# A two-layer graph-attention kernel: reordered beginning, x loaded later among the adjacency chunks, unread identity products on TensorE, and the last two residual blocks of the first layer shared over three engines

## The diff under test

- `w0` is loaded first on SyncE's queue (it was first on ScalarE's); of `x`, the first part comes behind chunk 0 (it was behind chunk 1), and the other three come behind chunks 4, 7 and 10 (they were behind chunks 2, 4 and 6).
- The preparation is rearranged: broadcast views of the vectors stand in for copied wide ones, the product of `b0` goes over a column of its own, the two rows of `u0` are made and kept apart, and of the first factor row the second half goes over a ScalarE copy and a GpSimd instruction.
- `keep_busy` issues products of the identity with itself into a buffer that nobody reads (15 in all: 4, 1, 1, 4 and 5) at five places of TensorE's preparation. `turn_mask(1)` moves from before the first products to behind the third of them.
- For blocks 6 and 7, `add_rows` is replaced: VectorE makes `empty`, `den` and `recip` (`divide_late`), ScalarE scales the mean row and the aggregate (`scale_late`), GpSimd adds both to the residual (`fill_late`, `add_late`), and VectorE takes the moments (`moments_late`). VectorE's places for divide, moments, shift and score are tiles 5, 10, 13, 17 and 9, 15, 18, 23 of segment 4, where `add_rows`, shift and score stood at 7, 10, 17 and 13, 16, 23.

```diff
+            sp.dma_start(w0_sb, w0).then_inc(w0_loaded, 16)
             for b in range(BLOCKS):
                 sp.dma_start(flat(feat[:, K * b:K * b + K, :]), feat_v[b]).then_inc(feat_loaded[b], 16)
             load_chunk(0)
-            load_chunk(1)
             load_x(0)
-            load_chunk(2)
-            load_x(1)
-            for n in range(3, CHUNKS):
+            for n in range(1, CHUNKS):
                 load_chunk(n)
-                if n == 4:
-                    load_x(2)
-                if n == 6:
-                    load_x(3)
+                if n in (4, 7, 10):
+                    load_x((n - 1) // 3)
...
+            pool.wait_ge(s1_rows_kept, 1)
+            pool.wait_ge(shift_made, 2)
+            second = r_rows[:, 0, BLOCK:2 * BLOCK]
+            G.tensor_scalar(second, second, bound_r[:, 0:1], spread[:, 0:1], ALU.add, ALU.min).then_inc(second_r_args_made, 1)
...
+            def fill_late(e):
+
+                pool.wait_ge(fill_made, e - BLOCKS + 3)
+                pool.wait_ge(resid_loaded[e % 2], 16 * (e // 2 + 1))
+                tiles = flat(rows[e % 2][:, :, :])
+                G.tensor_tensor(tiles, tiles, relu_pos[e % 2], ALU.add).then_inc(filled_made, 1)
+
+            def add_late(e):
+                pool.wait_ge(num_made, e + 1)
+                pool.wait_ge(filled_made, e + 1)
+                tiles = rows[e % 2][:, :, 1:D]
+                G.tensor_tensor(tiles, tiles, raw[e % 2].rearrange("p (s d) -> p s d", d=D)[:, :, 1:D], ALU.add).then_inc(late_added, 1)
+
             for e in range(0, BLOCKS, 2):
+                if e == BLOCKS - 2:
+                    fill_late(e)
+                    add_late(e)
+                    fill_late(e + 1)
                 make_rstd(e)
+                if e == BLOCKS - 2:
+                    add_late(e + 1)
...
-            make_mask(0)
-            make_mask(1)
-            store_mask(0)
+            make_mask_half(0, 0)
+            act.wait_ge(s1_rows_done, 2)
+            A.activation(r_rows[:, 0, BLOCK:2 * BLOCK], acc[1][1][:, :], ACT.Copy).then_inc(s1_rows_kept, 1)
+            make_mask_half(0, 1)
 
             act.wait_ge(bound_parts_made, 1)
             k0 = 1.0 - SLOPE[0]
             A.activation(factor_b[0][:, :], score0[:, :, 1], ACT.Exp, bias=bound_n[0][:, :]).then_inc(factors_made, 1)
             A.activation(factor_t[0][:, :], score0[:, :, 1], ACT.Exp, scale=-k0, bias=bound_t[0][:, :]).then_inc(factors_made, 1)
-            act.wait_ge(factors_made, 1)
-            A.activation(values[:, :, 0], factor_b[0][:, :], ACT.Copy).then_inc(factors_made, 1)
-            for h in range(2):
-                act.wait_ge(first_r_args_made, h + 1)
-                half = r_rows[:, 0, h * BLOCK:(h + 1) * BLOCK]
-                A.activation(half, half, ACT.Exp, scale=k0).then_inc(r_first_ready, 1)
+            store_mask(0)
+            act.wait_ge(first_r_args_made, 1)
+            half = r_rows[:, 0, 0:BLOCK]
+            A.activation(half, half, ACT.Exp, scale=k0).then_inc(r_first_ready, 1)
+            make_mask_half(1, 0)
+            act.wait_ge(second_r_args_made, 1)
+            half = r_rows[:, 0, BLOCK:2 * BLOCK]
+            A.activation(half, half, ACT.Exp, scale=k0).then_inc(r_first_ready, 1)
+            make_mask_half(1, 1)
...
+            def scale_late(e):
+                act.wait_ge(empty_made, e + 1)
+                act.wait_ge(mean_ready, 1)
+                for s in range(K):
+                    ins = A.activation(relu_pos[e % 2][:, s * D:(s + 1) * D], mean_row[:, :], ACT.Copy, scale=empty[:, s:s + 1])
+                ins.then_inc(fill_made, 1)
+                act.wait_ge(recip_made, e + 1)
+                for s in range(K):
+                    ins = A.activation(raw[e % 2][:, s * D:(s + 1) * D], misc[e % 2][:, s * D:(s + 1) * D], ACT.Copy,
+                                       scale=recip[:, s:s + 1])
+                ins.then_inc(num_made, 1)
+
             keep_agg(6)
             keep_agg(7)
+            act.wait_ge(mask_made, 2 * CHUNKS)
+            scale_late(6)
+            scale_late(7)
...
-                V.tensor_copy(w_wide[:, k * P:(k + 1) * P], w_cols[:, k:k + 1].to_broadcast([P, P])).then_inc(w_wide_made, 1)
-            V.tensor_copy(b_wide, w_cols[:, 2:3].to_broadcast([P, P])).then_inc(b_wide_made, 1)
-            dve.wait_ge(u_rows_done, 1)
-            V.tensor_copy(u0_rows, misc[0][:, 0:2 * P]).then_inc(u_rows_kept, 1)
+            V.tensor_copy(w_cols[:, :], misc[0][:, 2 * P:2 * P + 2]).then_inc(vec_kept, 1)
+
+            def keep_u0(k):
+                dve.wait_ge(u_rows_done, 2 - k)
+                V.tensor_copy(u0_rows[:, k * P:(k + 1) * P], misc[k][:, 0:P]).then_inc(u_rows_kept, 1)
+
+            keep_u0(1)
...
+            def divide_late(e):
+
+                got = misc[e % 2][:, :].rearrange("p (s d) -> p s d", d=D)
+                dve.wait_ge(agg_turned, e + 1)
+                if e > BLOCKS - 2:
+                    dve.wait_ge(fill_made, e - BLOCKS + 2)
+                V.tensor_scalar(empty[:, :], got[:, :, 0], 0.0, None, ALU.is_equal).then_inc(empty_made, 1)
+                dve.wait_ge(empty_made, e + 1)
+                V.tensor_tensor(den[:, :], got[:, :, 0], empty[:, :], ALU.add).then_inc(den_made, 1)
+                dve.wait_ge(den_made, e + 1)
+                dve.wait_ge(num_made, e)
+                V.reciprocal(recip[:, :], den[:, :]).then_inc(recip_made, 1)
+
+            def moments_late(e):
+                dve.wait_ge(late_added, e - BLOCKS + 3)
+                moments(e, rows[e % 2])
...
-            for seg in range(1, GROUPS + 1):
+            for seg in range(1, GROUPS):
...
+            for jt in range(TILES):
+                make_weights(GROUPS, jt)
+                for b, (divide_at, moments_at, shift_at, score_at) in enumerate(((5, 10, 13, 17), (9, 15, 18, 23))):
+                    e = BLOCKS - 2 + b
+                    if jt == divide_at:
+                        divide_late(e)
+                    if jt == moments_at:
+                        moments_late(e)
+                    if jt == shift_at:
+                        shift_rows(e)
+                    if jt == score_at:
+                        score_rows(e)
...
+            def keep_busy(count):
+
+                for _ in range(count):
+                    mm(turned[1][:, 0:P], ident[:, :], ident[:, :], start=True, stop=True)
...
             pe.wait_ge(const_ready, CONSTS)
-            pe.wait_ge(vec_loaded, 16 * 3)
-            turn(misc[0][:, 2 * P:2 * P + 3], vec_rows, ident[0:3, 0:3]).then_inc(vec_turned, 1)
-            turn_features(0)
+            keep_busy(4)
+            pe.wait_ge(vec_loaded, 16 * 2)
+            turn(misc[0][:, 2 * P:2 * P + 2], vec_rows, ident[0:2, 0:2]).then_inc(vec_turned, 1)
+            keep_busy(1)
             pe.wait_ge(w0_loaded, 16)
             pe.wait_ge(vec_kept, 1)
+            mm(misc[1][:, 0:P], w_cols[:, 1:2].to_broadcast([P, P]), w0_sb, start=True, stop=True).then_inc(u_rows_done, 1)
             mm(acc[1][0][:, 0:2], w0_sb, w_cols[:, 0:2], start=True, stop=True).then_inc(u_done, 1)
-            pe.wait_ge(w_wide_made, 2)
-            mm(misc[0][:, 0:P], w_wide[:, 0:P], w0_sb, start=True, stop=True)
-            mm(misc[0][:, P:2 * P], w_wide[:, P:2 * P], w0_sb, start=True, stop=True).then_inc(u_rows_done, 1)
+            turn_features(0)
             turn_features(1)
-            pe.wait_ge(u_kept, 2)
+            mm(misc[0][:, 0:P], w_cols[:, 0:1].to_broadcast([P, P]), w0_sb, start=True, stop=True).then_inc(u_rows_done, 1)
+            pe.wait_ge(u_kept, 1)
             score_features(0)
+            mm(acc[1][0][:, :], u_pair[:, 0:1].to_broadcast([P, P]), feat_t[:, 0:BLOCK], start=True, stop=True).then_inc(s1_rows_done, 1)
             score_features(1)
-            mm(acc[1][0][:, :], u1_wide, feat_t[:, 0:BLOCK], start=True, stop=True).then_inc(s1_rows_done, 1)
-            pe.wait_ge(b_wide_made, 1)
-            mm(misc[1][:, 404:406], b_wide, w_cols[:, 0:2], start=True, stop=False)
-            pe.wait_ge(biases_loaded, 16 * 2)
-            mm(misc[1][:, 404:406], ones[0:1, :], b_two, start=False, stop=True)
+            pe.wait_ge(biases_loaded, 16 * 3)
+            mm(misc[0][:, P:P + 2], b0_row, ones[0:1, 0:2], start=True, stop=True).then_inc(b0_turned, 1)
+            mm(acc[1][1][:, :], u_pair[:, 0:1].to_broadcast([P, P]), feat_t[:, BLOCK:2 * BLOCK], start=True, stop=True).then_inc(s1_rows_done, 1)
             pe.wait_ge(extremes_made, 1)
+            pe.wait_ge(u_rows_kept, 1)
             turn(misc[1][0:2, 256:256 + P], extremes[:, :], ident[:, :]).then_inc(ext_turned, 1)
-            turn_mask(0)
+            pe.wait_ge(b_col_kept, 1)
+            mm(misc[0][:, 404:406], b_col[:, :].to_broadcast([P, P]), w_cols[:, :], start=True, stop=False)
+            mm(misc[0][:, 404:406], ones[0:1, :], b_two, start=False, stop=True).then_inc(shift_done, 1)
+            keep_busy(1)
             pe.wait_ge(ext_diag_made, 1)
```

(78 more changed lines are left out.)

## The program it belongs to

```python
def layer0(inlayer, inlayer2, adj, W, b, w1, b1, w2, b2):      # slope 0.01
    h = inlayer2 @ W.T + b
    logits = (h @ w1 + b1)[:, None] + (h @ w2 + b2)[None, :]
    bias = -1e9 * (1.0 - (adj > 0))
    return softmax(leaky_relu(logits, 0.01) + bias, axis=-1) @ inlayer

def layer1(inp, adj, W, a):                                    # slope 0.2
    h = inp @ W
    e = leaky_relu((h @ a[:128, 0])[:, None] + (h @ a[128:, 0])[None, :], 0.2)
    return elu(softmax(where(adj > 0, e, -1e12), axis=1) @ h)

x = layernorm(x + layer0(x, L0_gnn_inlayer2, adj, ...))
x = layernorm(x + layer1(x, adj, ...))
```

## The kernel as it stood

| what | value |
|---|---|
| time, median of 3 runs | 518.97 us (518.95 to 519.42) |
| the profiled execution | 520.37 us, span 518.5 us |
| TensorE busy | 497.0 us, 96% of the span |
| VectorE busy | 430.7 us, 83% |
| ScalarE / GpSimd busy | 234.0 us, 45% / 128.0 us, 25% |
| TensorE idle before the products at line 1104, ended by VectorE's weights | 1.5 us in all |
| TensorE idle before `turn_mask`, ended by ScalarE's mask | 2.8 us in two waits |
| mean granted TensorE clock | 0.989 |

### Its profile

One profiled execution on the slowest core, in us unless ns is written; L12 is line 12 of the kernel. 1 busy time (PEld: TensorE's weight loads), 2 busy tenths in 40 slices (PEclk: granted clock), 3 DMA queues, 4 the chain that ended last, 5 costly groups with the idle time before them and its releaser, 6 DMA issues.

```text
span 518.5 us, 4957 instructions
## 1 busy us (share of the span) xinstructions
PE 497.0 (96%) x1437; PEld 241.8 (47%) x1437; DVE 430.7 (83%) x872; ACT 234.0 (45%) x416; POOL 128.0 (25%) x101
## 2 busy tenths in 40 slices
PE   6879999999999999999999989999999999999991
PEld 5434455545445544554444434444444444444441
DVE  4879797799868998688987999899988999699433
ACT  3777656667766677667771103023102111023132
POOL 0399990013201041011400143012201120022111
PEclk9989999999999999999999999999999999999997
DMA  8999799888989889898721000100020011001100
GB/s 309 384 386 376 256 293 318 286 280 274 338 268 298 271 298 324 270 300 283 235 87 41 21 1 20 41 1 27 15 81 1 0 41 40 1 1 40 40 20 21
DMA packets 44120, 85.42 MB, mean 165 GB/s; under 512 B 3065, under 2 KB 3646, under 8 KB 44094
## 3 DMA queue, kind: packets, MB, share of 16 engines
q1 hardware_dynamic: 39648, 76.75, 43.6%
q10 hardware_dynamic: 4446, 8.36, 4.6%
HBM read 80.87 MB, written 4.23 MB: 164 GB/s over the span
## 4 chain that ended last, share of the span: by engine, by line
PE 89%; DVE 5%; DMA 2%; issue 1%; ACT 1%; POOL 0%; ACTq 0%; POOLq 0%; DVEq 0%
PE acc L1104 79%; PE turned L1032 5%; DVE weights L813 3%; DMA adj_in<-in_adj_dram 2%; PE misc L1135 1%; PE acc L1022 1%; PE misc L1123 1%; DMA mask_t<-in_L_gnn_b_dram 1%; DVE rows L844 0%; ACT mask L502 0%; DVE agg L882 0%; DVE rows L836 0%; PE acc L1059 0%; PE acc L1049 0%; PE acc L1016 0%
## 5 line engine op out<-in xcount | busy, mean ns | idle before, releaser
L1104 PE MATMUL acc<-weights,values 128*128 128x512 f32 x736 | 332.3, 595 | 1.5 <-DVE weights L813 1.5
L813 DVE SCALAR_TENSOR_TENSOR weights<-r_rows,factor_t,mask_t 128x1024 f32<-128x1024 f32 x184 | 236.8, 1320 | 39.0 <-PE acc L1104 36.0
L1104 PEld LDWEIGHTS acc<-weights,values 128*128 128x128 f32 x736 | 134.3, 191 | 145.2 <-issue 135.8
L502 ACT ACTIVATE mask<-adj_in 128x1024 fp8e4<-128x1024 int32 x128 | 128.4, 1048 | 7.1 <-DMA adj_in<-in_adj_dram 7.1
L1104 PE MATMUL acc<-mask_t,values 128*128 128x512 f32 x272 | 119.0, 592 | 0.0
L813 DVE SCALAR_TENSOR_TENSOR mask_t<-r_rows,factor_t,mask_t 128x1024 f32<-128x1024 f32 x68 | 88.5, 1351 | 3.9 <-PE acc L1104 3.9
L441 POOL TENSOR_TENSOR rstd<-variance,half_neg 128x4 f32<-128x4 f32 x16 | 28.7, 1796 | 217.5 <-DVE variance L869 178.9
L1104 PEld LDWEIGHTS acc<-mask_t,values 128*128 128x128 f32 x272 | 51.4, 190 | 63.1 <-issue 59.3
L510 ACT ACTIVATE mask_t<-turned 128x512 f32<-128x512 f32 x64 | 38.1, 596 | 69.2 <-PE turned L1032 66.5
L1032 PEld LDWEIGHTS turned<-ident,mask 128*128 128x128 f32 x256 | 32.5, 143 | 37.3 <-issue 32.8
L576 ACT ACTIVATE adj_in<-adj_in,shift_n,rstd 128x128 f32<-128x128 f32 x28 | 11.5, 482 | 74.3 <-DVE shift_n L873 74.3
(11 more groups left out here) (148 smaller groups left out, 219.8 us busy)
## 6 DMA issues: line engine op xcount, KB each, us to landing
adj_in<-in_adj_dram SPq DMA_DIRECT2D x128, 512.0 KB, 4.3
mask_t<-in_L_gnn_inlayer_dram SPq DMA_DIRECT2D x8, 256.0 KB, 4.7
mask_t<-in_x_dram SPq DMA_DIRECT2D x4, 512.0 KB, 10.6
r_rows<-r_dram ACTq DMA_DIRECT2D x4, 512.0 KB, 4.5
rows<-in_x_dram ACTq DMA_DIRECT2D x8, 256.0 KB, 4.0
x_dram<-rows ACTq DMA_DIRECT2D x8, 256.0 KB, 3.3
adj_in<-x_dram SPq DMA_DIRECT2D x8, 256.0 KB, 2.6
out_dram<-adj_in ACTq DMA_DIRECT2D x7, 256.0 KB, 2.0
```

Of the source, the lines that this page charges most:

```text
L502: A.activation(mask[:, n % 2, h * 2 * BLOCK:(h + 1) * 2 * BLOCK], flat(adj_in[:, n % SLOTS, 2 * h:2 * h + 2, :]), ACT.Relu, scale=BIG, sat ...
L813: V.scalar_tensor_tensor(place_of(n), r_rows[:, seg % 2, :], factor_t[layer][:, jt:jt + 1], mask_bytes(g, q, k, 0, GROUP), ALU.max, ALU.mu ...
L1104: ins = mm(acc[seg % 2][b][:, :], values[:, jt, :], place_of(n)[:, b * BLOCK:(b + 1) * BLOCK], start=jt == 0, stop=jt == TILES - 1)
```

## Measured

New time over old: 0.9966, so close to no change.

The changed kernel takes 517.49 us (median of 8, 515.96 to 517.93), the kernel before 519.19 us in the same comparison: ratio 0.9966, 95% interval 0.9951 to 0.998, about 1.7 us faster.

A forecast was written before the change was run, and what follows sets the result against it. The prediction took TensorE, busy 96% of the span, to bound the kernel, with time won only where it waits or runs slowly: 518.97 - 1.36 (opening) - 1.2 (segment 4) = 516.4 us, range 514.2 to 518.4.

The forecast's parts named there:

- Segment 4: In segment 4, eight instructions per block leave VectorE, so 1.2 us of 1.5 us of TensorE's waits are won.
- Chunk 5: In the opening, the DMA bounds chunk 5's mask; one part of x less ahead of it brings it 1.36 us earlier.
- The half clock: Behind turn_mask(5), the 0.50 clock and its 1.7 us loss over eight matmuls stay; if it goes, 514.7 us.
- The unread products: In the opening, they fill TensorE's waits before the first products and cost about nothing.
- The way to the other side: GpSimd's chain late, VectorE stalls at both blocks' moments, ring dry some 2 us each: 521.6 us; chance of slower 0.08.
- The first term: In the opening, chunk 5 arriving earlier behind one part of x less: 1.36 us won.
- the second: In segment 4, TensorE's waits for weights shortened by taking work off VectorE: 1.2 us won.

## Looking back

### Why the forecast came out near the time though half its mechanism was wrong

**The main cause.** The gain is in segment 4, the first of layer 1, where TensorE waited for weights because VectorE, which makes them, also finishes the last two blocks of layer 0 there. In the kernel before, VectorE worked on block 6 from 285.80 to 290.46 us without making a tile of weights, then made six tiles, then worked on block 7 from 297.72 to 302.05 us. The first piece was the longer one, 4.7 us, and TensorE's timeline shows no wait behind it; behind the second, 4.3 us, TensorE waited 0.95 us, and later 0.52 us. An estimate from these rows says why: TensorE uses up a tile in 1.7 us (23 tiles in 39.5 us), so over three of the ring's four in the 5.9 us until block 6 was done and the next tile made, and the six tiles in 7.3 us put back under two. With the additions cut from the moments and the work of both blocks moved to other tiles, but every instruction still on VectorE, the same 92 matmul records took 39.8 us instead of 41.8 and the kernel 516.8 us, ratio 0.9961 (0.9947 to 0.9975). Which of these moves counted, the cut or the places, no run separates. Sharing the work with ScalarE and GpSimd as well gave 39.5 us and, with the old opening, 516.23 us, ratio 0.9946 (0.9929 to 0.9962). So most of the gain is the places; what sharing adds, 0.35 us in these traces, is within the intervals. The new opening with the old finish took 520.14 us, ratio 1.0017 (1.0004 to 1.0029): it costs about 0.9 us. 0.9946 with 0.0017 added is 0.9963, near the 0.9966 of the whole change.

**Segment 4 (forecast: 1.2 us won of 1.5 us of visible waits, because eight instructions per block leave VectorE).** The place was right, the term too small and its reason wrong. The rows gave 41.8 - 39.5 = 2.3 us, more than the waits alone (0.95 + 0.52 us), since the records between the waits add up to more as well: 15.88 + 7.13 + 17.43 = 40.44 us in three stretches, where the unbroken one took 39.65. VectorE stayed as full as before (9.83 of 10 us), so room on it was not what counted; where its other work stands between the tiles was. Nor did all of the removed work become room: the three tiles of weights that VectorE made beside GpSimd's large additions took 1.8 to 2.3 us each, the others of the segment 1.2 to 1.3.

**Chunk 5 (forecast: 1.36 us earlier, since one part of x less stands ahead of it on a DMA that bounds the opening).** In the changed kernel's trace this step failed: `turn_mask(5)`, the transposition of chunk 5's mask, came at 33.01 us, before at 32.09. The change also moved the transposition of chunk 1's mask behind the third first product, at 23.2 us where it had been at 17.9. ScalarE stores that mask before it makes the next, so chunk 2's mask came later, and with three slots the load of chunk 5 waits for it: it was issued at 25.36 us, before at 21.09, and the DMA fell from 389 to 284 GB/s meanwhile. ScalarE then worked without a break until `turn_mask(5)`, 9.85 us after the transposition of chunk 1's mask, and in three other kernels with the new opening the distance was the same, 9.8 to 9.9 us. With chunk 1's mask made earlier on ScalarE it stayed 9.82 us, so a guess of mine, that the slot which this mask frees was the cause, fell. The bound had passed from the DMA to TensorE and ScalarE in turn; a count of the bytes ahead can't see that. Where TensorE's preparation ended earlier, the count came out: with one GpSimd instruction of a later stretch moved (the root of the second layer's bound) and the same opening, one execution had the transposition of chunk 1's mask at 20.7 us, ScalarE waited for the DMA again, and `turn_mask(5)` came at 30.87 us, 1.2 us earlier than before and near the forecast. So the step left out that a later preparation takes the bound over.

**The half clock (forecast: it stays, 1.7 us).** In the changed kernel's trace the granted clock is 1.00 (2.4 GHz) behind `turn_mask(5)` and eight matmuls take 3.60 us, not 5.29. But the unchanged opening has the same 3.60 us in the run with the new finish alone, where the wait was 0.86 us. Of the waits ahead of `turn_mask(5)`, the half clock, 0.50 (1.2 GHz), followed those of 2.4 us, in the kernel before and in the run with the places of segment 4 changed alone, and none of those of 0.9 to 1.2 us. It is no fixed cost of the old code, and no gain of the new one can be booked on it. The Trainium skill, page "TensorE: Matmul & The Clock Gate", section "HAM oscillation — how this bites in real kernels", says that idle gaps on TensorE bring the half clock; for the waits ahead of `turn_mask(5)` these rows agree, while the fall told in the last section came without such a gap.

**The unread products (forecast: about nothing).** In the changed kernel the nine around `turn_mask(0)` ran at half clock and held TensorE for 1.9 and 2.3 us. Without them the first product started 2.9 us earlier, but TensorE had waited 2.2 us for weights and the first six records took 5.46 us at half clock instead of 3.16, so that `turn_mask(5)` came only 0.6 us earlier. The time was 517.76 us with a spread of 516.5 to 520.4, so neither a cost nor a gain is shown.

**The way to the other side (forecast: GpSimd's chain late in segment 4, VectorE stalled, 521.6 us).** It didn't happen there: for block 6 the chain took 5.6 us, near the 5.5 of the forecast, and VectorE never waited for it. A wait of this kind came in segment 0 instead, which the forecast passed over. The second part of x lands later, so GpSimd's 24 tiles of values begin at 28.58 us instead of 21.66. Its sums of x follow them, and the root of the second layer's bound stands behind the sums. The chain of waits of the changed kernel (start us, us, what) has:

```profile
28.58 35.29 POOL values L422 x24
...
79.80 0.54 POOL bound L442
...
80.58 1.20 DVE weights L863
...
81.92 3.67 PE acc L1199 x8
```

VectorE waits 4.4 us for the bound (1.7 before) and TensorE 0.5 us for VectorE. Against the trace of before the changed kernel is 0.77 us ahead at 48 us (a `turn_mask` at 48.56 against 49.33) and 0.11 us at 82 us. That lead is the half clock of before, though: the old opening with the new finish, in an execution without it, is 1.07 us ahead of the changed kernel at 48 us (47.49) and 1.80 us at segment 4 (284.70 against 286.50). So in these traces the new opening loses 1.1 us by 48 us, at `turn_mask(5)`, and most of the other 0.7 us at 82 us. With the root moved ahead of GpSimd's last four additions, VectorE's wait was 0.5 us, TensorE's was gone, and the kernel took 516.0 us, ratio 0.9942 (0.9926 to 0.9958), as fast as the old opening with the new finish. But with chunk 1's mask moved as well it took 516.84 us, ratio 0.996 (0.9946 to 0.9974), and without nine of the unread products the wait at 82 us was gone with the root where it was. That the wait costs time in the changed kernel's trace is shown by the rows; how much of the 0.9 us it is stays open.

**The sum.** Forecast 1.36 + 1.2 = 2.6 us, measured 1.7. The first term was absent (a loss of about 0.9 us instead), the second about twice as large. That 516.4 us lies near the measured 517.49 is luck: the two errors have opposite signs.

### What to carry to other kernels

Where one engine feeds another through a ring, follow how full the ring is past each piece of the producer's other work: here the second of two pieces, six tiles apart, emptied it, not the first and longer one. Spreading the pieces over more tiles gained 0.4% without taking an instruction off a full engine. When a load is moved later, follow all that its first reader does afterwards in program order, to the last thing that another engine waits for. A queue's bytes set an arrival only as long as its slots are freed in time, so ask who frees them under the new order. And a lead between two traces counts only if both, or neither, have the same dip of the clock.

### What was not expected of the hardware

In the changed kernel the granted clock fell to 0.50 at about 10.8 us, with no idle time just ahead of it, and stayed there until about 20.5 us:

```profile
9.00:10.00 1.00, 1.00 (x10) 0.90 (x8) 1.00 (x11) 0.00 (x0) 0.00 (x0) 1.00 1.06 406
10.00:11.00 1.00, 1.00 (x5) 0.55 (x4) 1.00 (x11) 0.00 (x0) 0.00 (x0) 0.81 1.04 398
...
20.00:21.00 1.00, 1.00 (x3) 0.50 (x2) 1.00 (x4) 1.00 (x3) 0.00 (x0) 0.57 1.05 387
```

In the trace with the root of the bound moved alone, whose opening is the same code, it fell later, between 12 and 14 us, and was back by 18 us; `turn_mask(5)` then came at 30.87 us instead of 33.01. So the time of `turn_mask(5)` differs by 2 us between executions of the same opening, and in these two traces the half clock in the preparation goes with it. Why it fell while TensorE was at work wasn't settled.
